# Layer 0 attention: the reciprocal softmax sum moves from the head outputs (before the output product) to the sums into X (after it)

## The chip, the cores and the metric

One Trainium2 chip, one of its cores. The metric is the device time of one execution of the whole program in microseconds (us). An execution with the hardware profiler on has a span and an own time; the others have only a time. The engines are called as the profile calls them: PE (TensorE matmul), PEld (its weight loads), DVE (VectorE), ACT (ScalarE), POOL (GpSimd), SP (SyncE, here only DMA issue).

## What is computed

Two transformer layers with modulated layer norms on x of 2 x 1024 x 256, all float32. The change touches the attention of layer 0 alone: 4 groups of 4 heads, head width 128, causal, one key and one value per group.

```python
q = einsum('bim,ghmd->bghid', x, w_aq);  k = einsum('bim,gmd->bgid', x, w_ak);  v = einsum('bim,gmd->bgid', x, w_av)
q, k = rope(q), rope(k)
s = einsum('bghid,bgjd->bghij', q * qk_mult, k * qk_mult) - 1e30 * mask
p = softmax(s, axis=-1)
o = einsum('bghij,bgjd->bghid', p, v)
r = einsum('bghid,ghdm->bim', o, w_ao)
x = x + ga * r
```

After it follow layer 0's feed-forward part, layer 1's attention (16 heads, 256 channels) and layer 1's 64 experts with 6 of them per token.

## The kernel before

The rows of x (tile X) lie in SBUF as 16 tiles of 128 rows, 8 for each of the two batches. Attention of layer 0 runs over 8 groups of work, one for each pair (g, b) of head group and batch; `group(g, b, last)` is the work of one, a loop (`Fori`) holds the pairs of g = 0, 1, 2, and g = 3 is written out behind it. Every engine walks the same table of steps, made once by `attention_steps`; the engines meet at semaphores. `copies_first` makes ACT's and DVE's versions of the table, in which a score's exponent (ACT) or maximum (DVE) is put behind the next copy of that engine. The steps, written as letter, row tile i, and head or key tile j:

- **S i.h**: PE makes the scores of row tile i and head h in one of two sco banks (L449, and L450 for the mask). DVE takes the row maximum (L915), ACT the exponent with its row sum into rsum (L722). S needs the exponent of two scores before. **N 0.h** is the same for row tile 0 of the next group.
- **T i.j**: PE turns the probabilities of 4 heads and key tile j (L488) into ptp[c % 2]; ACT (even c, L740) or DVE (odd c, L936) copies them to PTs. T i.0 needs the exponents of the whole row tile. At T i.0 DVE also makes rinv, the reciprocals of rsum (L933).
- **A i.j**: PE multiplies by the values and accumulates in OTp, all 4 heads side by side, channels on the partitions (L499).
- **R i**: the normalisation. OTp has a head's rows along the free axis, so a row's factor has to stand in every partition: PE turns rinv, broadcast over 128 columns, into mis (L511, 4 transposes), ACT copies mis to Rs (L744), and DVE multiplies OTp by Rs into OTs (L941).
- **O i**: the output product. PE adds the 4 heads' products OTs x WO into mis[:, 0:256] (L523), DVE adds that to X (L945). O i stands two row tiles behind S, at S i+2.
- **P half.m**: PE projects one head's query or the keys for one half of the rows (L434) into mis, ACT copies it (L728), POOL applies the rotary embedding (L1238 to L1244).

One PSUM bank, mis, takes R, O and P in turn. Before each of these PE waits until the one before has been read: `user` in PE's `group` remembers it (L455 to L466), and the wait is on xadd (DVE's sums into X) behind an O, on rs (ACT's copy) behind an R, on pc (ACT's copy) behind a P. A group's last steps are A 7.7 and O 7; the next group's first is S 1.0, since its row tile 0 was done by the N steps. POOL starts a group when the last xadd of the one before is there (L1253): it copies the values (L1256) and scales WO by the gate (L1263).

Of the kernel before, what the change touches and what calls it, by code (L numbers as in the profile page):

```python
# [8 lines left out]
ALU = mybir.AluOpType  # L9
# [3 lines left out]
P = 128  # L13
B, T, M = 2, 1024, 256
# [23 lines left out]
def attention_steps(np_):  # L38
# [9 lines left out]
    for i in range(TT + 1):  # L48
# [10 lines left out]
        for h in range(HG):  # L59
# [17 lines left out]
    steps.append(("O", TT - 1, 0, 0))  # L77
    return steps, turn, heads
# [27 lines left out]
NS = HG * TT  # L106

# [7 lines left out]
def program(nc, a, out):  # L115
    with ExitStack() as ctx:
# [245 lines left out]
        def _(pe):  # L362
# [61 lines left out]
            def attention(L):  # L424
                s, np_ = AT[L], NPROJ[L]

# [25 lines left out]
                def group(g, b, last):  # L452
                    n = g * B + b
                    before = n * (2 * np_) + np_
                    user = ("O", TT - 1, -1)  # L455
                    for kind, i, j, c in STEPS[L]:
                        if kind == "P" and c >= np_ and last:
                            continue
                        if kind in "ROP":
                            if user[0] == "O":  # L460
                                pe.wait_ge(s["xadd"], (n + user[2]) * TT + (user[1] + 2))
# [4 lines left out]
                            user = (kind, c if kind == "P" else i, 0)  # L466
# [40 lines left out]
                        elif kind == "R":  # L507
                            pe.wait_ge(s["rinv"], n * TT + (i + 1))
                            if L == 0:
                                for h in range(HG):  # L510
                                    last_ = tr(mis[:, h * P:(h + 1) * P], rinv[:, i % 2, h:h + 1].to_broadcast([P, P]), ident[:])  # L511
                            else:
                                for h in range(HG):
                                    last_ = mm(mis[h % 2 * 64:h % 2 * 64 + 64, h // 2 * P:(h // 2 + 1) * P],  # L514
                                               rinv[:, i % 2, h:h + 1].to_broadcast([P, 64]), ident[:], start=True, stop=True)
                            last_.then_inc(s["rt"], 1)
                        else:
# [175 lines left out]
        def _(act):  # L693
# [23 lines left out]
            def attention(L):  # L717
# [12 lines left out]
                def group(g, b, last):  # L730
                    n = g * B + b
                    before = n * (2 * np_) + np_
                    for kind, i, j, c in ACT_STEPS[L]:
# [125 lines left out]
        def _(v):  # L859
# [50 lines left out]
            def attention(L):  # L910
# [7 lines left out]
                def row_statistics(n, t):  # L918

                    v.wait_ge(s["xadd"], n * TT + (t % TT + 2))  # L920
                    ve.bn_stats(st[:, t, :], X[:, t, :]).then_inc(LNS["BD"[L]]["stats"], 1)

                def group(g, b, last=False):
                    n = g * B + b
                    for kind, i, j, c in DVE_STEPS[L]:
                        if kind == "O" and last and i:
# [519 lines left out]
```

## Time and profile before

| what | value |
|---|---|
| median of 3 runs | 2346.69 us (2343.29 to 2347.09) |
| profiled execution, own time | 2344.51 us |
| its span | 2342.7 us |
| mean granted clock of TensorE, share of full speed | 0.967 |
| PE busy over the span | 2112.8 us, 90% |
| DVE / ACT / POOL busy | 1037.6 / 895.9 / 994.9 us |
| layer 0's attention in the span | about 115 us to 1067 us |

A busy time is the union of an engine's instructions; matmuls are pipelined, so what one step of PE costs is read from its start to the start of the next. In the timeline an x4 for 128x512 or x8 for 128x256 counts two records for each float32 matmul. A bracket at a row's end gives the idle time of that engine before it and what ended it.

### The profile page before, as it was taken

To read this page: it belongs to the slowest core of one execution; us is meant where nothing else is said; L and a number is where in the kernel's file an instruction comes from. 1 tells how busy PE (TensorE), PEld (TensorE's weight loads), DVE (VectorE), ACT (ScalarE), POOL (GpSimd) and SP (SyncE) were. 2 spreads that over 40 slices of the span, in tenths; PEclk is the share of its full clock that TensorE was granted. 3 is DMA by queue.
4 is the path that set the end of the run, shared out by engine and by line. 5 is a ranking of instruction groups with operands and counts; after the bars stand their busy time and mean duration, and the time that the engine had idled before them with its cause. 6 is when DMAs were issued, how large, how long until landed. Compare 5 with 4: busy or idle time off the path is not lost.

```text
span 2342.7 us, 32168 instructions
## 1 busy us (share of the span) xinstructions
PE 2112.8 (90%) x10544; PEld 1310.2 (56%) x10544; DVE 1037.6 (44%) x2070; ACT 895.9 (38%) x2179; POOL 994.9 (42%) x841
## 2 busy tenths in 40 slices
PE   8799999999999999995699999999999996878884
PEld 5555555555555555553455555555555555866662
DVE  4533333333333333345644444434444455873334
ACT  2143433333333333344544444444444442223331
POOL 1244443444444444402455334453344502347773
PEclk9799999999999999998799999999999998999997
DMA  6000000000000000000000000000000004019996
GB/s 220 9 1 1 21 1 1 1 21 1 1 1 21 0 1 0 28 1 0 0 1 1 1 1 1 1 1 1 1 1 1 3 19 164 18 47 241 247 238 165
DMA packets 47536, 86.67 MB, mean 37 GB/s; under 512 B 7872, under 2 KB 34496, under 8 KB 46784
## 3 DMA queue, kind: packets, MB, share of 16 engines
q1 hardware_dynamic: 35136, 68.30, 8.6%
q0 software_dynamic: 12288, 16.79, 4.3%
q8 instruction: 82, 1.34, 0.2%
q14 instruction: 30, 0.25, 0.0%
HBM read 67.89 MB, written 17.17 MB: 36 GB/s over the span
## 4 chain that ended last, share of the span: by engine, by line
PE 73%; DVE 7%; issue 7%; DMA 5%; POOL 4%; ACT 2%; SPq 1%; DVEq 0%; POOLq 0%; ACTq 0%
PE sco L449 21%; PE ps L488 12%; PE ps L499 10%; PE ps L523 7%; PE ps L503 6%; PE ps L434 6%; DMA routed_sum<-big,toku 4%; PE ps L436 2%; PE ps L410 2%; POOL routed_sum L1350 2%; DVE nmax L915 1%; PE ps L514 1%; PE ps L511 1%; PE sco L450 1%; POOL big L1343 1%
## 5 line engine op out<-in xcount | busy, mean ns | idle before, releaser
L722 ACT ACTIVATE big<-sco,nmax 128x896 f32<-128x896 f32 (+7 forms) x512 | 378.3, 739 | 335.9 <-DVE nmax L915 333.0
L1238 POOL TENSOR_TENSOR rtv<-big,att 128x512 f32<-128x512 f32 (+1 forms) x134 | 170.5, 1272 | 737.7 <-ACT big L728 725.8
L936 DVE COPY PTs<-ps 128x512 f32<-128x512 f32 x288 | 199.3, 692 | 609.4 <-PE ps L488 609.4
L915 DVE TENSOR_REDUCE nmax<-sco 128x1 f32<-128x896 f32 (+7 forms) x512 | 383.5, 752 | 192.4 <-PE sco L450 190.8
L488 PE MATMUL ps<-ident,big 128*128 128x128 f32 x2304 | 344.2, 278 | 27.8 <-ACT big L722 27.8
L488 PEld LDWEIGHTS ps<-ident,big 128*128 128x128 f32 x2304 | 253.9, 141 | 199.4 <-issue 149.5
L740 ACT ACTIVATE PTs<-ps 128x512 f32<-128x512 f32 x288 | 172.0, 597 | 451.1 <-PE ps L488 449.0
L449 PE MATMUL sco<-hT,big 128*128 128x512 f32 (+3 forms) x768 | 305.9, 509 | 18.0 <-issue 16.1
L499 PE MATMUL ps<-PTs,att 128*128 128x512 f32 x576 | 299.3, 601 | 0.0
L449 PEld LDWEIGHTS sco<-hT,big 128*128 128x128 f32 x768 | 134.8, 192 | 158.1 <-issue 144.7
L449 PE MATMUL sco<-big 128*128 128x512 f32 (+3 forms) x512 | 193.7, 482 | 15.0 <-issue 14.3
L523 PE MATMUL ps<-att,OTs 128*128 128x256 f32 x768 | 188.1, 381 | 12.4 <-DVE OTs L941 12.4
L503 PE MATMUL ps<-PTs,att 128*64 128x256 f32 x1152 | 185.0, 400 | 0.2 <-POOL att L1259 0.2
L1244 POOL TENSOR_TENSOR big<-rtv 128x512 f32<-128x512 f32 (+1 forms) x134 | 171.0, 1276 | 10.5
L1242 POOL TENSOR_TENSOR rtv<-big,att 64x512 f32<-64x512 f32 (+1 forms) x134 | 170.7, 1274 | 10.5
L1240 POOL TENSOR_TENSOR rtv<-big,att 64x512 f32<-64x512 f32 (+1 forms) x134 | 170.5, 1272 | 10.5
L449 PEld LDWEIGHTS sco<-big 128*128 128x128 f32 x512 | 96.9, 195 | 121.8 <-issue 114.5
L523 PEld LDWEIGHTS ps<-att,OTs 128*128 128x128 f32 x768 | 135.9, 190 | 35.4 <-issue 13.4
L434 PE MATMUL ps<-hT,att 128*128 128x512 f32 x308 | 145.7, 595 | 7.5 <-ACT Rs L744 6.0
L728 ACT ACTIVATE big<-ps 128x512 f32<-128x512 f32 x134 | 80.0, 597 | 165.3 <-PE ps L434 127.0
L941 DVE TENSOR_TENSOR OTs<-ps,Rs 128x512 f32<-128x512 f32 (+1 forms) x128 | 71.4, 558 | 149.7 <-PE ps L499 78.3
L1350 POOL DMA_INDIRECT routed_sum<-big,toku x64 | 101.6, 1587 | 37.9 <-issue 17.4
(195 smaller groups left out, 2612.8 us busy)
## 6 DMA issues: line engine op xcount, KB each, us to landing
att<-in_we SPq DMA_DIRECT2D x64, 496.0 KB, 3.9
routed_sum<-big SPq DMA_DIRECT2D x2, 2176.0 KB, 16.1
vbig<-routed_sum SPq DMA_DIRECT2D x8, 512.0 KB, 8.0
big<-in_wmod SPq DMA_DIRECT2D x2, 1536.0 KB, 8.3
att<-in_we SPq DMA_DIRECT2D x64, 48.0 KB, 4.2
att<-in_wq SPq DMA_DIRECT2D x4, 640.0 KB, 4.1
h_rows<-big SPq DMA_DIRECT2D x17, 128.0 KB, 1.7
X<-in_x SPq DMA_DIRECT2D x1, 2048.0 KB, 12.0
```

The lines of the kernel that those rows point to most:

```text
L434: last = mm(o, WQ[:, k, m, :], hT[:, k, cols], start=(k == 0), stop=(k == KT - 1))
L449: mm(o[:, c0:c1], QT[:, j, i * P:(i + 1) * P], k_rhs, start=True, stop=(c1 < w))
L488: last_ = tr(ptp[c % 2][:, h * P:(h + 1) * P], Pr[:, i % 2, h, j * P:(j + 1) * P], ident[:])
L499: last_ = mm(OTp[:, :], Vs[:, j, :], PTs[:, c % 2, :], start=(j == 0), stop=(j == i))
L503: last_ = mm(OTp[half * 64:half * 64 + 64, 0:256], Vs[:, j, 0:KVR], pt[:, half], start=(j == 0), stop=(j == i))
L523: last_ = mm(mis[:, 0:M], OTs[:, h * P:(h + 1) * P], WO[:, h, :], start=(h == 0), stop=(h == nh - 1))
L722: af(Pr[:, i % 2, j, 0:(i + 1) * P], sco[c % 2][:, 0:(i + 1) * P], ACT.Exp, bias=nmax[:, c % 2:c % 2 + 1], accum_out=rsum[:, i % 2, j:j + ...
L740: af(PTs[:, 0, :], ptp[0][:, :], ACT.Copy).then_inc(s["ptA"], 1)
L915: ve.tensor_reduce(nmax[:, c % 2:c % 2 + 1], sco[c % 2][:, 0:(i + 1) * P], AX.X, ALU.max, negate=True).then_inc(s["nmax"], 1)
L936: ve.tensor_copy(PTs[:, 1, :], ptp[1][:, :]).then_inc(s["ptV"], 1)
L1242: gp.tensor_tensor(r[mid:P, 1, :], q[lo:mid], rope[lo:mid, 1, w], ALU.mult).then_inc(s["ropem"], 1)
L1244: gp.tensor_tensor(q[lo:P], r[lo:P, 0, :], r[lo:P, 1, :], ALU.add).then_inc(s["qk"], 1)
```

## The change

Layer 0's R step loses PE's transposes and ACT's copy; DVE's multiplication by Rs becomes a plain copy of OTp to OTs. The O step of a row tile becomes two, O i.0 for heads 0 and 1 and O i.1 for heads 2 and 3. Each has two matmuls that don't accumulate but fill mis[:, 0:256] and mis[:, 256:512]. DVE then adds each half to X in an instruction of its own, `scalar_tensor_tensor`: X = mis half * rinv[:, i % 2, h] + X, four for a row tile, each waiting for the one before. The second O of a tile stands before A i+1.1 (for tile 0 before R 1), and at the end of a group right behind the first. xadd of layer 0 counts 4 for a row tile. Layer 1 stays as it was.

```diff
@@ attention_steps
                 if step[0] == "A" and step[2] == 0 and i >= 2 and not output:
                     steps.append(("O", i - 2, 0, 0))
                     output = True
+                elif step[0] == "A" and step[2] == 1 and i >= 3 and np_ > HG:
+                    steps.append(("O", i - 2, 1, 0))
+                if step == ("R", 1, 0, 0) and np_ > HG:
+                    steps.append(("O", 0, 1, 0))
                 steps.append(step)
...
     steps.append(("O", TT - 1, 0, 0))
+    if np_ > HG:
+        steps.append(("O", TT - 1, 1, 0))
...
+XADDS, XB = (HG * TT, TT), (2 * HG + 1, 1)
@@ PE, group
-                    user = ("O", TT - 1, -1)
+                    user = ("O", TT - 1, -1, 2 if L == 0 else 1)
                     for kind, i, j, c in STEPS[L]:
-                        if kind == "P" and c >= np_ and last:
+                        if kind == "P" and c >= np_ and last or kind == "R" and L == 0:
                             continue
                         if kind in "ROP":
                             if user[0] == "O":
-                                pe.wait_ge(s["xadd"], (n + user[2]) * TT + (user[1] + 2))
+                                pe.wait_ge(s["xadd"], (n + user[2]) * XADDS[L] + (user[1] * per + (2 if L == 0 else 1) * user[3] + XB[L]))
...
-                            nh = HG if L == 0 else 2
-                            for h in range(nh):
-                                last_ = mm(mis[:, 0:M], OTs[:, h * P:(h + 1) * P], WO[:, h, :], start=(h == 0), stop=(h == nh - 1))
+                            for a in range(2):
+                                if L == 0:
+                                    h = 2 * j + a
+                                    last_ = mm(mis[:, a * M:(a + 1) * M], OTs[:, h * P:(h + 1) * P], WO[:, h, :],
+                                               start=True, stop=True)
...
@@ ACT, group
-                        elif kind == "R":
+                        elif kind == "R" and L == 1:
@@ DVE, group
                                 v.wait_ge(s["exp"], n * NS + (HG * i + HG + 2))
+                                if L == 0:
+                                    v.wait_ge(s["xadd"], n * XADDS[0] + ((i - 1) * HG + XB[0]))
                                 ve.reciprocal(rinv[:, i % 2, :], rsum[:, i % 2, :]).then_inc(s["rinv"], 1)
...
                             v.wait_ge(s["av"], n * TT + (i + 1))
-                            v.wait_ge(s["rs"], n * TT + (i + 1))
-                            w = HG * P if L == 0 else 2 * P
-                            ve.tensor_tensor(OTs[:, 0:w], OTp[:, 0:w], Rs[:, 0:w], ALU.mult).then_inc(s["ot"], 1)
+                            if L == 0:
+                                ve.tensor_copy(OTs[:, :], OTp[:, :]).then_inc(s["ot"], 1)
...
                         elif kind == "O":
-                            v.wait_ge(s["op"], n * TT + (i + 1))
                             xt = X[:, b * TT + i, :]
-                            ve.tensor_tensor(xt, mis[:, 0:M], xt, ALU.add).then_inc(s["xadd"], 1)
+                            if L == 0:
+                                v.wait_ge(s["op"], n * (2 * TT) + (2 * i + j + 1))
+                                for a in range(2):
+                                    h = 2 * j + a
+                                    v.wait_ge(s["xadd"], n * XADDS[0] + (i * HG + h + XB[0]))
+                                    ve.scalar_tensor_tensor(xt, mis[:, a * M:(a + 1) * M], rinv[:, i % 2, h:h + 1], xt,
+                                                            ALU.mult, ALU.add).then_inc(s["xadd"], 1)
```

How the table moves is seen at two places of PE, each before and after. The first is the section of score row tile 6, from the last value product of the section before to the projection P 0.1. In the kernel before, L449 and L450 are a score, L488 a T, L523 an O, L499 an A and L434 the projection; REGISTER_ALU prepares a wait's number.

```order
L449 MATMUL sco<-big 128x512
L449 MATMUL sco<-big 128x384
L450 MATMUL sco<-maskb,identb 128x128
L486 REGISTER_ALU
L488 MATMUL ps<-ident,big 128x128 x8
L523 MATMUL ps<-att,OTs 128x256 x4
L499 MATMUL ps<-PTs,att 128x512
L449 MATMUL sco<-big 128x512
L449 MATMUL sco<-big 128x384
L450 MATMUL sco<-maskb,identb 128x128
L488 MATMUL ps<-ident,big 128x128 x4
L495 REGISTER_ALU
```

Behind these rows come A 5.1, T 5.3 and the projection. In the changed kernel (L457 and L458 a score, L496 a T, L528 an O, L507 an A, L442 the projection) the same place reads:

```order
L528 MATMUL ps<-att,OTs 128x256 x2
L507 MATMUL ps<-PTs,att 128x512
L457 MATMUL sco<-big 128x512
L457 MATMUL sco<-big 128x384
L458 MATMUL sco<-maskb,identb 128x128
L496 MATMUL ps<-ident,big 128x128 x4
L469 REGISTER_ALU
L528 MATMUL ps<-att,OTs 128x256 x2
L503 REGISTER_ALU
L507 MATMUL ps<-PTs,att 128x512
L496 MATMUL ps<-ident,big 128x128 x4
L469 REGISTER_ALU
```

The second half of the output product now stands behind T 5.2, and only A 5.1 and T 5.3 lie between it and the projection that needs mis.

The second place is the end of a group on PE, in the kernel before (L511 is R 7, L499 A 7.6 and A 7.7):

```order
L499 MATMUL ps<-PTs,att 128x512
L465 REGISTER_ALU
L511 MATMUL ps<-ident,rinv 128x128 x4
L499 MATMUL ps<-PTs,att 128x512
L523 MATMUL ps<-att,OTs 128x256 x4
```

and in the changed kernel:

```order
L507 MATMUL ps<-PTs,att 128x512 x2
L473 REGISTER_ALU
L522 REGISTER_ALU
L528 MATMUL ps<-att,OTs 128x256 x2
L469 REGISTER_ALU
L528 MATMUL ps<-att,OTs 128x256 x2
L448 REGISTER_ALU
```

The transposes are gone, and the two halves of the last output product follow each other with nothing of PE between them.

## Rows read from the trace of the kernel before

**Rows 1.** Busy time by stretch: columns as in the header's order PE, PEld, DVE, ACT, POOL

```profile
115.00:350.00 235.00, 228.90 (x940) 136.03 (x941) 87.58 (x145) 91.40 (x199) 107.56 (x90) 0.99 0.02 6
```

**Rows 2.** Groups of instructions by line and shape: busy us, mean ns | idle before

```profile
L511 PE MATMUL ps<-ident,rinv 128*128 128x128 f32 x256 | 39.1, 275 | 0.0
...
L941 DVE TENSOR_TENSOR OTs<-ps,Rs 128x512 f32<-128x512 f32 x64 | 44.3, 692 | 92.1 <-PE ps L499 78.3 <-ACT Rs L744 13.8
...
L945 DVE TENSOR_TENSOR X<-ps,X 128x256 f32<-128x256 f32 x128 | 53.8, 420 | 47.9 <-PE ps L523 47.4
```

**Rows 3.** Source line L1044, DVE: duration in ns min/median/max

```profile
L1044 DVE SCALAR_TENSOR_TENSOR X<-big,t,X x16: 479/480/485, 1099.0 to 1105.0; 128x256 f32<-128x256 f32 x16
```

**Rows 4.** Timeline, from R 7 of one group to P 1.1 of the next

```profile
232.02 0.60 PE L511 MATMUL ps<-ident,rinv 128*128 128x128 f32 x4
...
232.46 1.02 PE L499 MATMUL ps<-PTs,att 128*128 128x512 f32 x2
...
233.52 0.69 DVE L941 TENSOR_TENSOR OTs<-ps,Rs 128x512 f32<-128x512 f32 x1 [1.27 <-PE ps L499]
234.35 1.97 PE L523 MATMUL ps<-att,OTs 128*128 128x256 f32 x8 [0.88 <-DVE OTs L941]
236.16 0.59 PE L449 MATMUL sco<-rtv,big 128*128 128x256 f32 x2
...
236.84 0.42 DVE L915 TENSOR_REDUCE nmax<-sco 128x1 f32<-128x256 f32 x1
...
237.92 0.70 PE L449 MATMUL sco<-rtv,big 128*128 128x256 f32 x2
...
238.51 0.60 PE L511 MATMUL ps<-ident,rinv 128*128 128x128 f32 x4
...
239.88 1.98 PE L434 MATMUL ps<-hT,att 128*128 128x512 f32 x4 [0.76 <-ACT Rs L744]
```

**Rows 5.** Timeline of DVE behind the start, dependent instructions, POOL at work from 100.26

```profile
98.99 0.69 DVE L956 TENSOR_TENSOR big<-big,att 128x512 f32<-128x512 f32 x1
99.71 0.69 DVE L957 TENSOR_TENSOR big<-big,att 64x512 f32<-64x512 f32 x1
...
101.60 1.59 POOL L1240 TENSOR_TENSOR rtv<-big,att 64x512 f32<-64x512 f32 x1
...
102.11 1.64 DVE L959 TENSOR_TENSOR big<-big 128x512 f32<-128x512 f32 x1
```

**Rows 6.** Timeline at T 7.0, behind score S 7.3

```profile
213.78 1.22 DVE L915 TENSOR_REDUCE nmax<-sco 128x1 f32<-128x1024 f32 x1
...
216.29 1.09 PE L488 MATMUL ps<-ident,big 128*128 128x128 f32 x8 [0.72 <-ACT big L722]
```

**Rows 7.** Timeline at P 1.2 of a group

```profile
246.27 0.55 DVE L915 TENSOR_REDUCE nmax<-sco 128x1 f32<-128x384 f32 x1
...
248.34 1.88 PE L434 MATMUL ps<-hT,att 128*128 128x512 f32 x4
```

**Rows 8.** Timeline at A 5.1, T 5.3 and P 0.1 of a group

```profile
182.38 1.02 PE L499 MATMUL ps<-PTs,att 128*128 128x512 f32 x2
...
183.19 1.08 DVE L915 TENSOR_REDUCE nmax<-sco 128x1 f32<-128x896 f32 x1
183.24 0.60 PE L488 MATMUL ps<-ident,big 128*128 128x128 f32 x4
183.68 1.88 PE L434 MATMUL ps<-hT,att 128*128 128x512 f32 x4
```

**Rows 9.** Timeline behind P 1.4: N 0.1, ACT's copy, A 7.1

```profile
221.96 0.38 PE L449 MATMUL sco<-rtv,big 128*128 128x128 f32 x2
222.16 0.60 ACT L728 ACTIVATE big<-ps 128x512 f32<-128x512 f32 x1 [1.12 <-PE ps L434]
...
222.24 1.08 PE L499 MATMUL ps<-PTs,att 128*128 128x512 f32 x2
```

**Rows 10.** Timeline at the loop's turn, first score of the next round

```profile
357.91 0.69 PE L449 MATMUL sco<-big 128*128 128x256 f32 x2 [1.96 <-issue]
```

More of the change, by code:

```diff
@@ L425, in attention @@
                 s, np_ = AT[L], NPROJ[L]
+                per = XADDS[L] // TT
                 def project(b, half, m, done, o=mis[:, :], open_=0):
@@ L465, in group @@
                                 pe.wait_ge(s["pc"], before + (user[1] + 1))
-                            user = (kind, c if kind == "P" else i, 0)
+                            user = (kind, c if kind == "P" else i, 0, j + 1)
                         if kind == "P":
@@ L508, in group @@
                             pe.wait_ge(s["rinv"], n * TT + (i + 1))
[L509 to L515, printed above, removed]
+                            for h in range(HG):
+                                last_ = mm(mis[h % 2 * 64:h % 2 * 64 + 64, h // 2 * P:(h // 2 + 1) * P],
+                                           rinv[:, i % 2, h:h + 1].to_broadcast([P, 64]), ident[:], start=True, stop=True)
                             last_.then_inc(s["rt"], 1)
@@ L520, in group @@
                                 pe.wait_ge(s["wos"], n + 1)
-                            nh = HG if L == 0 else 2
-                            for h in range(nh):
-                                last_ = mm(mis[:, 0:M], OTs[:, h * P:(h + 1) * P], WO[:, h, :], start=(h == 0), stop=(h == nh - 1))
+                            for a in range(2):
[3 more added lines that the diff above has]
+                                               start=True, stop=True)
+                                else:
+                                    last_ = mm(mis[:, 0:M], OTs[:, a * P:(a + 1) * P], WO[:, a, :], start=(a == 0), stop=(a == 1))
                             last_.then_inc(s["op"], 1)
@@ L918, in row_statistics @@
                 def row_statistics(n, t):
-                    v.wait_ge(s["xadd"], n * TT + (t % TT + 2))
+                    v.wait_ge(s["xadd"], n * XADDS[L] + ((t % TT + 1) * (XADDS[L] // TT) + XB[L]))
                     ve.bn_stats(st[:, t, :], X[:, t, :]).then_inc(LNS["BD"[L]]["stats"], 1)
@@ L925, in group @@
                     for kind, i, j, c in DVE_STEPS[L]:
-                        if kind == "O" and last and i:
+                        if kind == "O" and j == 0 and last and i:
                             row_statistics(n, b * TT + i - 1)
@@ L938, in group @@
                             v.wait_ge(s["av"], n * TT + (i + 1))
-                            v.wait_ge(s["rs"], n * TT + (i + 1))
-                            w = HG * P if L == 0 else 2 * P
-                            ve.tensor_tensor(OTs[:, 0:w], OTp[:, 0:w], Rs[:, 0:w], ALU.mult).then_inc(s["ot"], 1)
+                            if L == 0:
+                                ve.tensor_copy(OTs[:, :], OTp[:, :]).then_inc(s["ot"], 1)
+                            else:
+                                v.wait_ge(s["rs"], n * TT + (i + 1))
+                                w = 2 * P
+                                ve.tensor_tensor(OTs[:, 0:w], OTp[:, 0:w], Rs[:, 0:w], ALU.mult).then_inc(s["ot"], 1)
                         elif kind == "O":
-                            v.wait_ge(s["op"], n * TT + (i + 1))
                             xt = X[:, b * TT + i, :]
-                            ve.tensor_tensor(xt, mis[:, 0:M], xt, ALU.add).then_inc(s["xadd"], 1)
+                            if L == 0:
[5 more added lines that the diff above has]
+                                                            ALU.mult, ALU.add).then_inc(s["xadd"], 1)
+                            else:
+                                v.wait_ge(s["op"], n * TT + (i + 1))
+                                ve.tensor_tensor(xt, mis[:, 0:M], xt, ALU.add).then_inc(s["xadd"], 1)
                     if last:
@@ L1024, in _ @@
             attention(0)
-            v.wait_ge(AT[0]["xadd"], B * G * TT + 1)
+            v.wait_ge(AT[0]["xadd"], B * G * XADDS[0] + XB[0])
             statistics("B", rows_made=True)
@@ L1212, in _ @@
                 pool.sem_inc(s["exp"], 2)
-                pool.sem_inc(s["xadd"], 1)
+                pool.sem_inc(s["xadd"], XB[L])
             for s, k in ((s_qk1c, 2), (s_hrow, 2), (s_shf, 2), (s_zf, 1), (s_sh, 2), (s_hst[0], 16), (s_hst[1], 16), (s_ex, 1),
@@ L1252, in group @@
                     before = n * (2 * np_) + np_
-                    pool.wait_ge(s["xadd"], n * TT + 1)
+                    pool.wait_ge(s["xadd"], n * XADDS[L] + XB[L])
                     settle(pool, s_passed)
```

1 line of the change is left out of this document (added).

## The prediction

> **What bounds the kernel now.** I read the busy times by stretch first. Between 115 and 350 us, two of the eight groups of layer 0's attention, PE is busy 228.9 of 235 us, DVE 87.6 and ACT 91.4 [rows 1]. So PE's own work sets the pace, and the reader should look at two things only: how much of PE's time a step takes, and where PE stands still because DVE or ACT is not ready. The other engines have more than half of their time free, so their work counts only where PE waits for it. The timeline of one group then shows, step by step, what PE waits for. The later stages of the program don't change.
>
> **A tick for each step.** From start to start, R takes 0.44 us of PE (232.02 to 232.46) and an A 0.86 (182.38 to 183.24); T costs as R, 0.44 (183.24 to 183.68) [rows 4, 8]. O takes 1.81 us behind a wait, from 234.35 to 236.16 [rows 4]; its four equal products make a half 0.87. An instruction of DVE follows the PE step it waits for by 0.20 us (the last A ends at 232.46 + 0.86, the multiplication starts at 233.52), and PE follows DVE by 0.14 (it ends at 234.21, O starts at 234.35) [rows 4].
>
> **What goes on PE.** Eight R's in a group, 8 x 0.44 = 3.52 us. (The group of L511 has only 39.1 us busy for 256 transposes [rows 2], since ends are modelled; the distance of starts is what the next step sees, 64 x 0.44 = 28 us.) Not all of it comes back:
> - R 0 also holds up P 1.1: it starts at 238.51, and P 1.1 only at 239.88, since ACT's copy has to leave mis [rows 4]. All 1.37 us go, 0.93 more than R itself.
> - R 6 fills a wait. T 7.0 needs the exponent of the last score, the maximum before it starts at 213.78, and PE already stands 0.72 us before T 7.0 [rows 6]. Nothing comes back there; the wait becomes 0.44 longer.
> - R 7 stands between A 7.6 and A 7.7. A 7.7 needs DVE's copy of T 7.7, 0.20 + 0.69 + 0.14 = 1.03 us behind it, and A 7.6 covers 0.86. Of the 0.44, 0.17 stay.
>
> Gain in a group: 3.52 + 0.93 - 0.44 - 0.17 = **3.84 us**.
>
> **What becomes cheaper at no gain.** ACT's copies to Rs go, 64 of them; ACT was mostly waiting. DVE's multiplication, 692 ns [rows 2], becomes a copy of the same 512 columns out of PSUM, which I take at the same price. It now waits only for A, which in rows 4 was the last to come anyway.
>
> **What is added.** On DVE a 420 ns sum [rows 2] becomes four scaled sums. No row has that operation with one input in PSUM. Above stands its all-SBUF form, 480 ns for 128x256 [rows 3]; below the plain sum, 420. I take 0.48, as the row scalar is the only difference between the two. Each waits for the one before it: dependent instructions leave 0.03 us (98.99 + 0.69 to 99.71) [rows 5]. A pair takes 0.48 + 0.03 + 0.48 = 0.99 us, and the next user of mis can start 0.20 + 0.99 + 0.14 = **1.33 us** behind the half product, if DVE is free. With four sums of 0.48 for one of 0.42, DVE has 1.5 us more for each of 64 tiles, 96 us; it has 147 us free in 235 [rows 1], so this costs only where PE stands behind it. These are the places, in order in a group:
> - **P 1.2** behind O 0.0. DVE is at the maximum of S 2.0 until 246.82, so mis is free at 246.82 + 0.99 + 0.14 = 247.95. PE would be there 0.87 (the half that comes later) before 248.34, at 247.47 [rows 7]. Wait 0.48.
> - **P 0.4** behind O 3.1. Only A 4.1 lies between, 0.86. Wait 1.33 - 0.86 = 0.47.
> - **P 0.1** behind O 4.1. T 5.2 comes 0.87 earlier, as the first O is halved, and so does the maximum of S 6.1, now 182.32 to 183.40; the pair stands behind it on DVE, and mis is free at 183.40 + 0.99 + 0.14 = 184.53. PE is there at 183.68 as before, behind A 5.1 and T 5.3 [rows 8]. Wait 0.85.
> - **P 0.3** behind O 5.1 and **P 1.4** behind O 6.0 have the same form, with 2.16 and 1.30 us of PE between; together I take 0.15.
> - **O 6.1** behind P 1.4. It needs ACT's copy, 222.16 + 0.60 + 0.14 = 222.90, and N 0.1 covers PE only to 222.24 [rows 9]. Wait 0.66.
> - **The end of the group.** O 7.1 stands right behind O 7.0 and waits the whole 1.33. Where the next group follows without a loop's turn, DVE is also still at the second pair when S 1.0 is done: the pair ends at 234.35 + 0.87 + 1.33 + 0.87 + 0.20 + 0.99 = 238.61, where the maximum started at 236.84; that is 1.77 late, 0.4 more than S 1.0 itself, and S 1.2 at 237.92 hangs on that exponent [rows 4]. Half of the groups end so: 0.2 on average.
>
> Loss in a group: 0.48 + 0.47 + 0.85 + 0.15 + 0.66 + 1.33 + 0.20 = **4.14 us**. The other second halves (O 0.1, O 1.1, O 2.1) have no projection close behind them and cost nothing; what hides their sums is two or more PE steps each, and without that cover each would cost up to 1.33. POOL's copy of the values starts about 2 us later at a group's start, before A 0.0 needs it; this too I take at nothing, since P 1.1 alone lasts 1.7 us ahead of A 0.0.
>
> **The sum.** Eight groups, 8 x (4.14 - 3.84) = +2.4 us. The last pair stands at the end of the attention with nothing beside it, 0.99 - 0.42 = +0.6. At the three turns of the loop PE stands 1.96 us before S 1.0 [rows 10]; DVE has its turn behind the second pair now, later than PE, and I bound that between 0 and 1 us for each and take +1.5 in all. Together +4.5 us. The profiled execution has 2344.5 us (span 2342.7 and 1.8 around it), so it would be 2349.0; the median of the runs lies 2.2 above it, and my forecast for a median is 2346.7 + 4.5 = **2351**. About 0.2%, 4.7 us, is what a measurement of this kernel can tell from no change: large terms of both signs that nearly cancel.
>
> **The rivals.**
> - **The sums collide with POOL (slower).** A sum of two SBUF tensors that takes 0.69 us takes 1.64 when POOL works beside it, whose own instruction grows to 1.59 [rows 5]. The scaled sum reads X and the row scalar from SBUF. If the scalar counts as a second input, P 1.2 is where it decides, as POOL applies the rotary embedding there: two sums x 0.95 x 8 groups = +15 us, 2366. It decides as soon as a scaled sum at that place lasts over 0.6 us. Against it: the plain sum, with one SBUF input, averages 420 ns over 128 places [rows 2]. The Trainium skill, SBUF — State Buffer, section "SBUF: two separate sides", states that a VectorE instruction with two SBUF inputs and a GpSimd instruction exclude each other; by that rule, the trace agrees for the all-SBUF sums. The skill's page DVE: scalar operands, raw-bit mode, write accounting and state across instructions, section "Scalar operands", states that a pointer scalar does not take up the second tensor stream; by that the sum stays at +4.5. I give it 1 in 10.
> - **The waits for mis are not extra (faster).** If DVE takes the sums ahead of what I placed before them, or PE would have stood later anyway as it does before T 7.0, the four waits of the projections go: (0.48 + 0.47 + 0.85 + 0.15) x 8 = 15.6 us less, 2335. For it: one such absorbing wait is seen [rows 6]. Against it: all four lie before scores that were not waiting. Chance 0.17.
> - **DVE's sequencer adds to each pair (slower).** The order of DVE shows register work ahead of many of the waits. If each pair costs 0.1 us more, the seven places give 0.1 x 7 x 8 = +5.6, 2357. Nothing in the rows prices it. Chance 0.23.
> - **My forecast**, within a few us of +4.5: 0.5.
>
> **How the numbers follow.** The forecast's half splits around its value: about 0.35 below the bound of 4.7 counted from the old median, 0.15 above it. Of the sequencer's 0.23, 0.05 stays within. Of the faster case 0.15 is faster by over 0.2%, 0.02 within; small errors in my own terms (0.06 us at seven places in eight groups, with sums of 0.42, is 7 us for the 0.12 of a pair) give 0.04 more to faster, taken from the forecast. Collision 0.10 is slower. That makes slower 0.43, within 0.38, faster 0.19. The range goes from 2340, which cuts off the better part of the faster case, to 2366, where the collision lies: some 0.2 left out. Of the forecast alone the range is 2344 to 2356.
>
> **What would show it.** In the changed kernel's profile: no transposes of rinv in layer 0 and P 1.1 right behind S 1.2; scaled sums of 0.48 us with 0.03 between the two of a pair; PE idle before P 0.1, P 0.4, P 1.2 and O 7.1 with the scaled sum as its releaser, and before O 6.1 with ACT's copy; PE's idle time before T 7.0 up by 0.44; DVE busy up by about 96 us and ACT down by 38. Wrong would be: scaled sums far over 0.5 us (collision), PE's standing before S 1.2 or before a T grown by more than 0.5 (DVE as the bound of the exponents), or no idle time before the projections (faster case).

## The result, and the profile after

| | before | changed |
|---|---|---|
| median, lowest to highest, us | 2345.23, 2343.29 to 2347.09 (4 runs) | 2360.51, 2357.22 to 2361.67 (4 runs) |
| ratio, 95% interval | | 1.0061, 1.0045 to 1.0077 |
| profiled execution, own time / span | 2344.51 / 2342.7 | 2359.77 / 2357.6 |
| mean granted clock of TensorE | 0.967 | 0.961 |

The kernel is 15 us slower. The engines' part of the page of the changed kernel (busy us, share, instructions):

```profile
PE 2110.6 (90%) x10288; PEld 1287.3 (55%) x10288; DVE 1126.3 (48%) x2262; ACT 864.9 (37%) x2115; POOL 995.1 (42%) x841
```

DVE has 89 us more than before and ACT 31 less; PE has hardly less, though 256 transposes are gone. By stretch (columns as in [rows 1]; the column behind the five engines is the granted clock), the two groups of [rows 1] and one end of a group in each layer:

```profile
115.00:350.00 235.00, 225.43 (x883) 129.28 (x884) 107.80 (x189) 83.96 (x184) 108.55 (x91) 0.99 0.02 6
602.40:609.20 6.80, 5.02 (x15) 3.44 (x16) 1.45 (x5) 1.62 (x5) 3.76 (x5) 0.51 0.02 5
1380.60:1387.40 6.80, 5.25 (x21) 3.52 (x21) 1.36 (x4) 1.68 (x6) 1.77 (x3) 0.51 0.01 2
```

PE is no longer the pace everywhere: its idle time in two groups rose from 6.1 to 9.6 us. And in the two short stretches TensorE is granted half its clock, 1.2 GHz for 2.4.

**The waits.** The scaled sum in the source view of DVE (ns, min/median/max) and in the page's groups:

```profile
L962 DVE SCALAR_TENSOR_TENSOR X<-ps,rinv,X x256: 466/484/485, 125.0 to 1075.7; 128x256 f32<-128x256 f32 x128
L962 DVE SCALAR_TENSOR_TENSOR X<-ps,rinv,X 128x256 f32<-128x256 f32 x256 | 123.1, 481 | 50.8 <-PE ps L528 45.5
```

It takes 484 ns, and at most 485 at every place, POOL at work or not. The waits of PE in layer 0's attention (us, count, longest) show the projections (L442) behind it, and the output products (L528) behind it and behind ACT's copy:

```profile
PEld ps L442 <- DVE X L962: 17.8, 27, 1.2
PEld ps L528 <- DVE X L962: 11.0, 7, 1.6
PEld ps L528 <- ACT big L736: 7.9, 15, 0.6
```

Three of the places in the timeline (start, duration in us; in brackets the engine's idle time and what ended it). P 0.1, to be read against [rows 8]:

```profile
179.57 1.08 DVE L923 TENSOR_REDUCE nmax<-sco 128x1 f32<-128x896 f32 x1
180.49 0.60 PE L496 MATMUL ps<-ident,big 128*128 128x128 f32 x4
180.57 0.99 DVE L962 SCALAR_TENSOR_TENSOR X<-ps,rinv,X 128x256 f32<-128x256 f32 x2
181.62 1.98 PE L442 MATMUL ps<-hT,att 128*128 128x512 f32 x4 [0.53 <-DVE X L962]
```

T 5.3 (180.49) is the last work of PE before the projection. DVE makes a maximum first, then the pair, and PE starts 0.06 us behind the pair's end. From start to start the step before is 1.13 us where T costs 0.44: PE stands 0.69. T 7.0, against [rows 6], and O 6.1, against [rows 9]:

```profile
214.05 1.09 PE L496 MATMUL ps<-ident,big 128*128 128x128 f32 x8 [0.97 <-ACT big L730]
...
219.13 0.60 ACT L736 ACTIVATE big<-ps 128x512 f32<-128x512 f32 x1 [1.19 <-PE ps L442]
219.78 1.13 PE L528 MATMUL ps<-att,OTs 128*128 128x256 f32 x4 [0.41 <-ACT big L736]
```

The end of a group at which the loop turns, against [rows 4] and [rows 10]:

```profile
353.06 1.13 PE L528 MATMUL ps<-att,OTs 128*128 128x256 f32 x4 [0.78 <-DVE OTs L950]
354.32 1.00 DVE L962 SCALAR_TENSOR_TENSOR X<-ps,rinv,X 128x256 f32<-128x256 f32 x2 [1.31 <-PE ps L528]
355.38 1.13 PE L528 MATMUL ps<-att,OTs 128*128 128x256 f32 x4 [1.19 <-DVE X L962]
356.64 1.00 DVE L962 SCALAR_TENSOR_TENSOR X<-ps,rinv,X 128x256 f32<-128x256 f32 x2 [1.31 <-PE ps L528]
359.29 0.69 PE L457 MATMUL sco<-big 128*128 128x256 f32 x2 [2.77 <-issue]
359.87 1.14 PE L457 MATMUL sco<-big 128*128 128x256 f32 x2
```

Read it downwards: the first half, its pair of sums, the second half 2.32 us behind the first (0.87 of work, 1.45 of standing), then 2.77 us before the next score, where [rows 10] have 1.96. The score at 359.87 has 1.14 us for the same 128x256 x2 that took 0.69 just before: here the clock has fallen.

**The clock.** From each trace I add up the stretches at 0.5 in the two attentions. Before: 3.4 us in layer 0 and 6.8 in layer 1. Changed: 17.1 and 17.1. The same kernel run again: 17.1 and 13.7, in part at other ends of groups. All of them begin at the end of a group, between its last output products and the first scores of the next. The price shows in layer 1, whose code is the same: from its first value product to its last it takes 762.8 us before and 766.8 changed, 4.0 us for 10.3 us more at half clock, 0.39 us each. The layer's other traces in which it keeps its loop lie near: from 761.4 us with 3.4 at half clock (e4, below) to 770.8 with 23.9 (e3), a straight line through nine of the ten gives 0.42 (the tenth, e1, is spoken of at the end). Every run lists its granted clock and span, and 2 x (1 - clock) x span is its time at half clock; over 61 runs of the kernel before (clock 0.962 to 0.969), a straight line through these gives 0.39 too (correlation 0.82).

**Where the 15 us are.** Layer 1's first projection starts at 1152.6 before and 1162.7 changed: +10.1 by then. Layer 1's attention adds the 4.0, and what lies around it +0.8.

### The profile page after: what moved, and what is told of

Read it like the earlier page. It is cut to its first block, busy times and chain, and to the rows that moved or that the text cites. A ratio compares the mean times of both kernels' runs of the same rounds, so it can differ in the third digit from the quotient of the medians.

```text
span 2357.6 us, 31912 instructions
## 1 busy us (share of the span) xinstructions
PE 2110.6 (90%) x10288; PEld 1287.3 (55%) x10288; DVE 1126.3 (48%) x2262; ACT 864.9 (37%) x2115; POOL 995.1 (42%) x841
## 4 chain that ended last, share of the span: by engine, by line
PE 72%; DVE 9%; issue 8%; DMA 5%; POOL 3%; ACT 2%; SPq 1%; DVEq 0%; ACTq 0%; POOLq 0%
PE sco L457 21%; PE ps L496 11%; PE ps L507 10%; PE ps L511 6%; PE ps L442 6%; PE ps L528 5%; DMA routed_sum<-big,toku 3%; PE ps L444 3%; PE ps L531 2%; PE ps L417 2%; POOL routed_sum L1371 2%; DVE nmax L923 2%; DVE X L962 1%; PE ps L518 1%; POOL big L1364 1%
## 5 line engine op out<-in xcount | busy, mean ns | idle before, releaser
L496 PE MATMUL ps<-ident,big 128*128 128x128 f32 x2304 | 344.8, 278 | 29.8 <-ACT big L730 29.8
L496 PEld LDWEIGHTS ps<-ident,big 128*128 128x128 f32 x2304 | 254.4, 142 | 201.8 <-issue 152.8
L457 PE MATMUL sco<-hT,big 128*128 128x512 f32 (+3 forms) x768 | 308.2, 512 | 18.6 <-issue 16.7
L507 PE MATMUL ps<-PTs,att 128*128 128x512 f32 x576 | 296.0, 604 | 0.0
L457 PEld LDWEIGHTS sco<-hT,big 128*128 128x128 f32 x768 | 135.9, 194 | 159.5 <-issue 146.7
L457 PE MATMUL sco<-big 128*128 128x512 f32 (+3 forms) x512 | 194.8, 485 | 17.1 <-issue 16.0
L511 PE MATMUL ps<-PTs,att 128*64 128x256 f32 x1152 | 185.3, 400 | 0.0
L457 PEld LDWEIGHTS sco<-big 128*128 128x128 f32 x512 | 97.3, 196 | 123.8 <-issue 114.5
L442 PE MATMUL ps<-hT,att 128*128 128x512 f32 x308 | 149.3, 607 | 9.3 <-DVE X L962 7.4
L528 PE MATMUL ps<-att,OTs 128*128 128x256 f32 x512 | 137.2, 391 | 18.6 <-DVE X L962 9.3
L962 DVE SCALAR_TENSOR_TENSOR X<-ps,rinv,X 128x256 f32<-128x256 f32 x256 | 123.1, 481 | 50.8 <-PE ps L528 45.5
L507 PEld LDWEIGHTS ps<-PTs,att 128*128 128x128 f32 x576 | 94.3, 190 | 38.5 <-issue 13.9
```

The lines of the kernel that those rows point to most:

```text
L442: last = mm(o, WQ[:, k, m, :], hT[:, k, cols], start=(k == 0), stop=(k == KT - 1))
L457: mm(o[:, c0:c1], QT[:, j, i * P:(i + 1) * P], k_rhs, start=True, stop=(c1 < w))
L496: last_ = tr(ptp[c % 2][:, h * P:(h + 1) * P], Pr[:, i % 2, h, j * P:(j + 1) * P], ident[:])
L507: last_ = mm(OTp[:, :], Vs[:, j, :], PTs[:, c % 2, :], start=(j == 0), stop=(j == i))
L511: last_ = mm(OTp[half * 64:half * 64 + 64, 0:256], Vs[:, j, 0:KVR], pt[:, half], start=(j == 0), stop=(j == i))
L528: last_ = mm(mis[:, a * M:(a + 1) * M], OTs[:, h * P:(h + 1) * P], WO[:, h, :], start=True, stop=True)
```

## The experiments

Each kernel was timed beside the kernel before. A number "standing" is my sum, over layer 0's attention, of PE's time from start to start of its steps less what the step costs by the prediction's ticks: 53.5 us before, 90.0 changed.

**Is it only the loss of R that helps? (e1)** The kernel before without R in layer 0 (ACT's copy to Rs goes too), so the attention there stays unnormalised:

```diff
-                        if kind == "P" and c >= np_ and last:
+                        if kind == "P" and c >= np_ and last or kind == "R" and L == 0:
...
-                            v.wait_ge(s["rs"], n * TT + (i + 1))
-                            w = HG * P if L == 0 else 2 * P
-                            ve.tensor_tensor(OTs[:, 0:w], OTp[:, 0:w], Rs[:, 0:w], ALU.mult).then_inc(s["ot"], 1)
+                            if L == 0:
+                                ve.tensor_copy(OTs[:, :], OTp[:, :]).then_inc(s["ot"], 1)
```

> The kernel before without R in layer 0 (no transposes, no copy to Rs, DVE copies OTp to OTs), output product and sum as before; the attention of layer 0 stays unnormalised. It prices what the change takes away. My terms (R 0.44 us of PE eight times a group, 0.93 more at P 1.1, less 0.44 at T 7.0 and 0.17 at A 7.7) give 8 x 3.84 = 31 us less than before, about 2315. Rival, the time of R is mostly cover for other waits: half of that or less, 2330 or more. No new half-clock stretches of PE are expected by either.

2322.07 us, ratio 0.9899 (0.987 to 0.9929). Layer 1's first projection starts 27.3 us earlier. The gain is there, so the output product's side gives it all back and more. The total fell by less than the 31 us expected, and the expectation on the clock missed: the two attentions have 6.8 and 13.7 us at half clock against 3.4 and 6.8, some 4 us by the price above.

**The end of a group (e2).** In the changed kernel the last half goes to OTp's bank, which is free there, and waits for no sum; DVE's last pair reads it from there:

```diff
-                        if kind in "ROP":
+                        if kind in "ROP" and not (L == 0 and kind == "O" and i == TT - 1 and j == 1):
...
+                            bank = OTp if L == 0 and i == TT - 1 and j == 1 else mis
-                                    last_ = mm(mis[:, a * M:(a + 1) * M], OTs[:, h * P:(h + 1) * P], WO[:, h, :],
+                                    last_ = mm(bank[:, a * M:(a + 1) * M], OTs[:, h * P:(h + 1) * P], WO[:, h, :],
```

> The changed kernel, but the group's last half product (O 7.1) goes to OTp instead of mis, so PE does not wait for the first pair of sums there. Theory A (the wait itself, 1.45 us by the trace of the changed kernel, is the whole cost of the group's end): 8 x 1.45 = 12 us less than the changed kernel, 2349. Theory B (the longer standstill at the group's end also brings PE's granted clock down for 3 to 7 us in several groups, which costs more than the wait): the half-clock stretches in layer 0's attention go back from 17 us to about 3, and the time falls by 12 + 7 = 19 us or more, 2341 or less. Theory C (the stretches in layer 1 depend on where its loop turns fall and not on layer 0): layer 1's attention keeps or loses its added stretches without a relation to this edit.

2344.18 us, 0.9994 (0.9977 to 1.0012): 16 us below the changed kernel. Its turn of the loop in the timeline:

```profile
351.98 1.99 PE L529 MATMUL ps<-att,OTs 128*128 128x256 f32 x8 [0.78 <-DVE OTs L951]
353.24 2.04 DVE L964 SCALAR_TENSOR_TENSOR X<-ps,rinv,X 128x256 f32<-128x256 f32 x4 [1.31 <-PE ps L529]
355.78 0.69 PE L457 MATMUL sco<-big 128*128 128x256 f32 x2 [1.81 <-issue]
```

The wait at O 7.1 is gone, and the standing before the score is back at 1.81. Standing falls only from 90.0 to 77.5, since a part of the wait moves to S 1.2, which hangs on DVE's maximum behind four sums: at an end without a turn it stands 0.98 us (0.81 in the changed kernel, 0.30 before), at the two turns 1.4 and 1.6 (0.4). The half clock in the two attentions falls from 34.2 to 20.5 us (layer 0 alone from 17.1 to 6.8), and the granted clock of the ten runs, median 0.966, is that of the kernel before. The fall of 16 us lies between what theories A and B had: more than the wait, less than 19.

**The price of the second sum (e3).** One scaled sum for each half, heads 1 and 3 left out of X:

```diff
-                                for a in range(2):
-                                    h = 2 * j + a
+                                h = 2 * j
...
-                                    ve.scalar_tensor_tensor(xt, mis[:, a * M:(a + 1) * M], rinv[:, i % 2, h:h + 1], xt,
-                                                            ALU.mult, ALU.add).then_inc(s["xadd"], 1)
+                                ve.scalar_tensor_tensor(xt, mis[:, 0:M], rinv[:, i % 2, h:h + 1], xt,
+                                                        ALU.mult, ALU.add).then_inc(s["xadd"], 2)
```

> The changed kernel with one scaled sum for each half instead of two; heads 1 and 3 are left out of X. If the waits of PE behind mis are the length of DVE's pair, each shrinks by 0.48 + 0.03: P 0.4, P 0.1 and O 7.1 by 0.5, P 1.2 to nothing (0.32); about 1.8 us a group, 15 us, and some more if half-clock stretches go: 2338 to 2346. Rival (DVE's added 96 us sit on the chain of maxima and exponents): as DVE gets half of them back, waits before S and T would shrink too and it falls by more than 25 us. Rival (the sequencer's work at each wait is the cost, not the sums): under 5 us.

2341.95 us, 0.9992 (0.9974 to 1.001). PE stands 1.00 us before O 7.1 instead of 1.45, 0.18 before P 0.1 instead of 0.69, 0 before P 1.2. The waits are the pair's. It stood 17.5 us less and is 18.6 us faster than the changed kernel, at the same low clock of 0.960. So the standing was regained and the clock wasn't: a wait of 1.00 us at the group's end goes with as low a clock as one of 1.45.

**A wait at the end of a group alone (e4).** The kernel before, where behind O 7 DVE adds mis x 0 to X twice and PE waits for that:

```diff
+                            if L == 0 and i == TT - 1:
+                                pe.wait_ge(s["late"], n * 2 + 3)
...
+                            if L == 0 and i == TT - 1:
...
+                                for a in range(2):
+                                    v.wait_ge(s["late"], n * 2 + (a + 1))
+                                    ve.scalar_tensor_tensor(xt, mis[:, 0:M], 0.0, xt, ALU.mult, ALU.add).then_inc(s["late"], 1)
```

> The kernel before with only a longer standstill at the end of each group of layer 0: behind the sum into X, DVE adds mis x 0 to the row tile twice (chained, no effect on the result), and PE waits for the second before the next group. The wait is 0.20 + 0.42 + 0.03 + 0.48 + 0.03 + 0.48 + 0.14 = 1.78 us. Theory A (only the wait counts): 8 x 1.78 = +14 us on before, 2360. Theory B (PE's clock falls after such a standstill): more half-clock stretches in layer 0's attention than the 3 us of before, and the time rises by 18 us or more, 2363 or more.

2366.76 us, 1.0096 (1.0067 to 1.0126), the granted clock 0.963 to 0.964 against 0.966, and 13.6 us at half clock in layer 0's attention against 3.4: theory B, though more of the surplus is standing. At an end without a turn PE stands 1.85 us before the score, where it stood 0.08; at a turn:

```profile
353.81 0.59 PE L523 MATMUL ps<-att,OTs 128*128 128x256 f32 x2
...
359.49 1.22 PE L449 MATMUL sco<-big 128*128 128x256 f32 x2 [5.09 <-issue]
```

That is 5.3 us of standing at the first turn and 5.7 at the second, where the kernel before has 2.2: 3.1 and 3.5 more, not 1.8. The surplus, 1.4 and 1.8, is near the 1.73 us of the product that PE did during its turn before. So the turn on PE runs beside matmuls that are already handed over, and a wait ahead of it takes this cover away. The changed kernel fits: only a half is queued behind its wait, 0.87 of 1.73, and its turns stand 3.04 and 3.08 us (3.35 and 3.03 in its second trace, e8) against 2.20 and 2.18.

**Other places for the halves (e5).** e2's kernel, where the second halves of tiles 1 to 5 stand one step earlier, before T i+1.2 instead of before A i+1.1, and that of tile 6 one step later, before A 7.2:

```diff
-                elif step[0] == "A" and step[2] == 1 and i >= 3 and np_ > HG:
+                elif step[:1] + step[2:3] == (("A", 2) if i == TT else ("T", 2)) and i >= 3 and np_ > HG:
```

> The changed kernel with O 7.1 in OTp as in e2, and the second halves of tiles 1 to 5 one step earlier (before T i+1.2, so that T and A lie between them and the projection, and DVE sums before it copies T) and that of tile 6 later (before A 7.2, behind ACT's copy of P 1.4). If PE's waits behind mis are set by these distances, P 0.4 (0.58), P 0.1 (0.69) and O 6.1 (0.58) go to 0.1 or less: 1.7 us in each of seven groups, 12 us below e2, about 2332. Rival (waits move to the next step, as A i.2 then stands behind the later copy of T i.2): within 4 us of e2, 2340 to 2348.

2335.61 us, 0.9964 (0.9952 to 0.9976): faster than before. The same place, P 0.1:

```profile
180.15 1.08 PE L529 MATMUL ps<-att,OTs 128*128 128x256 f32 x4
...
181.36 1.00 DVE L964 SCALAR_TENSOR_TENSOR X<-ps,rinv,X 128x256 f32<-128x256 f32 x2
182.37 0.60 PE L496 MATMUL ps<-ident,big 128*128 128x128 f32 x4
182.81 1.88 PE L442 MATMUL ps<-hT,att 128*128 128x512 f32 x4
```

The projection has no bracket: PE doesn't stand. With the half product ahead of T 5.2, PE has T 5.2, A 5.1 and T 5.3 to do until the bank must be free, where it had the last two. P 0.1 and O 6.1 cost nothing now, P 0.4 0.05 or 0.24 us, and a new wait of 0.33 us stands before A 6.2. The gain over e2 is 8.6 us where 12 were expected.

**The loops (e6, e7, e9, e10).** Layer 0's rounds written out, in the kernel before (e6) and the changed one (e7), then both layers' (e9, e10). The edit in e9, the same for each engine:

```diff
-                with pe.Fori(0, G - 1) as g:
+                for g in range(G - 1):
```

> The kernel before with the rounds of layer 0's loop written out, so no turns there. Theory B (the clock falls behind the long standstill of a group's end with a turn in it): the 2 us before S 1.0 go at two turns, and the one half-clock stretch of layer 0's attention too; layer 0 about 6 us shorter. Layer 1's loop stays, and its stretches with it. Rival (fetching more code costs as much as the turns): no shorter.

> The changed kernel with the rounds of layer 0's loop written out. Theory B in the form that only standstills with a turn in them bring the clock down: no half-clock stretch is left in layer 0's attention, and it gets shorter by 2 x 2.9 us of standing and some 6 us of clock, 12 us in all, and comes to 1 to 5 us over e6. Rival (the 1.05 + 1.45 us of standing at the end of a group are enough by themselves): stretches stay, and it remains 10 us above e6.

> The kernel before with the loops of both attention layers written out. Layer 0 as in e6 (6 us shorter). Layer 1's attention has two turns too; if they bring its half-clock stretches (6.8 us in the profiled execution of before), it gets shorter by 2 x 2.8 us of standing and about 3 us of clock, in all about 8: 2331. Rival (layer 1's stretches come from elsewhere): they stay, and only the standing goes: 2334 or more.

> The changed kernel with both loops written out. If the share of the loss that fell into layer 1 (4 us in the first profiled pair) comes from the clock behind the turns of layer 1's loop, layer 1's attention lasts as long as in e9, within 1 us, with no stretches, and the difference to e9 is that of e7 to e6 without it: 8 to 11 us, all of it before layer 1. Rival (something in layer 1 itself got slower): layer 1 still 3 us or more longer than in e9.

| kernel | median us | ratio | 95% interval | half clock, layer 0 / 1, us |
|---|---|---|---|---|
| e6, before, layer 0 | 2339.05 | 0.998 | 0.9966 to 0.9995 | 0 / 6.8 |
| e7, changed, layer 0 | 2349.73 | 1.0018 | 1.0004 to 1.0032 | 6.8 / 6.8 |
| e9, before, both | 2326.13 | 0.9925 | 0.9905 to 0.9945 | 0 / 0 |
| e10, changed, both | 2337.89 | 0.997 | 0.9958 to 0.9982 | 3.4 / 0 |

With the loops written out the kernel before gets shorter, about as expected or more (e6, e9), so fetching more code doesn't eat the gain. e7 is a miss for the first reading and fits its rival: 6.8 us at half clock stay in layer 0 without any turn, and it remains 10.7 us above e6. So a turn isn't needed for the clock to fall; the waits at the end of a group are enough. One such end of e7, where the score takes 1.06 us and not 0.69 right behind the last half product:

```profile
595.32 1.10 PE L528 MATMUL ps<-att,OTs 128*128 128x256 f32 x4 [0.87 <-DVE OTs L960]
597.52 1.66 PE L528 MATMUL ps<-att,OTs 128*128 128x256 f32 x4 [1.10 <-DVE X L972]
598.97 1.06 PE L457 MATMUL sco<-big 128*128 128x256 f32 x2
```

e10 is 11.8 us above e9, where 8 to 11 were expected.

Layer 1's attention by stretch, of e9:

```profile
1173.60:1928.00 754.40, 730.92 (x4171) 415.19 (x4170) 338.47 (x596) 335.97 (x764) 309.85 (x257) 1.00 0.01 2
```

and of e10:

```profile
1179.00:1933.10 754.10, 730.55 (x4170) 415.14 (x4170) 338.48 (x596) 335.50 (x763) 311.02 (x258) 1.00 0.01 2
```

From its first value product to its last it takes 754.1 us in both, to 0.02 us, and in e11 too. So nothing of the change reaches layer 1 but, if anything, through its turns and the clock there. In layer 0, e7 stands 33.1 us more than e6, e10 31.8 more than e9, and both have R's 28.0 less: +5.1 and +3.8, of which half clock is some 2.7 and 1.3.

**Is the low clock the kernel's or one run's? (e8)** The changed kernel once more, with nothing edited.

> The changed kernel once more, as it is, for a second profiled execution. If the half-clock stretches of a kernel are set by its program, they stand at the same turns and group ends with the same lengths; if they depend on how an execution happens to lie against something else on the chip, they stand at other ends of groups, or are longer or shorter, in layer 1 too. Its time is 2357 to 2362 by the runs so far.

2358.31 us, 1.0062 (1.0042 to 1.0083), granted clock 0.960 to 0.963. All eight runs of the changed kernel lie at 0.959 to 0.963, the 61 of the kernel before at 0.962 to 0.969: that there is more half clock is the kernel's. At which ends it stands is not: the two traces of the changed kernel have it in part at different ends of groups (below).

**The best version (e11).** e5, both layers' loops written out, and DVE's maximum of S 2.0 put behind the sums of O 0.0, for P 1.2:

```diff
+        late = held == ("S", 2, 0, 2 * HG) and odd and ("O", 0, 1, 0) in steps
+        if late and (step[0] == "T" and step[2] == 0 or step[0] == "O"):
+            order.append(step)
+            continue
```

> e5 (last half product in OTp, second halves moved) with both loops written out, and DVE's maximum of S 2.0 behind the sums of O 0.0, to take P 1.2's wait of 0.32. By the sum: e5's 2336, less 14 for the loops, less 8 x 0.32 = 2.6: about 2320, faster than every other kernel. Rival (the later maximum of S 2.0 holds up S 2.2): no more than e5 less 14, and a new wait before S 2.2 or T 2.0.

2314.55 us, 0.9877 (0.9859 to 0.9895): faster than both kernels, 29 us below the one before by the ratio, and 5 below the expected 2320. P 1.2 stands 0.12 us instead of 0.32, and S 2.2 no longer than in e5 (0.10).

**All of them in one account.** For each kernel: the change in standing, with the excess of half clock (0.39 us each) taken out of it, less 28.0 where R is gone, and with the last sums at layer 0's end; the clock, from the median time at half clock of its runs against the 159 us of the kernel before; and -6.0 where layer 1's loop is written out (762.8 - 754.1, less 0.39 x 6.8). Beside it the measured difference, the ratio times 2345.

| kernel | standing | clock | layer 1 loop | sum | measured, 95% |
|---|---|---|---|---|---|
| changed | +3.8 | +11.5 | | +15.3 | +14.3 (10.6 to 18.1) |
| e8, again | +4.6 | +8.6 | | +13.2 | +14.5 (9.8 to 19.5) |
| e1 | -31.0 | +3.9 | | -27.1 | -23.7 (-30.5 to -16.7) |
| e2 | -4.7 | 0 | | -4.7 | -1.4 (-5.4 to 2.8) |
| e3 | -13.0 | +10.8 | | -2.2 | -1.9 (-6.1 to 2.3) |
| e4 | +15.2 | +6.1 | | +21.3 | +22.5 (15.7 to 29.5) |
| e5 | -11.9 | +1.6 | | -10.3 | -8.4 (-11.3 to -5.6) |
| e6 | -5.4 | -1.9 | | -7.3 | -4.7 (-8.0 to -1.2) |
| e7 | -2.4 | +4.7 | | +2.3 | +4.2 (0.9 to 7.5) |
| e9 | -5.0 | -7.7 | -6.0 | -18.7 | -17.6 (-22.3 to -12.9) |
| e10 | -1.9 | +0.8 | -6.0 | -7.1 | -7.0 (-9.8 to -4.2) |
| e11 | -20.0 | -2.6 | -6.0 | -28.6 | -28.8 (-33.1 to -24.6) |

Each sum lies inside its interval. Without the clock's column eight of the twelve would lie outside (changed, e8, e1, e3, e4, e5, e7, e9). Beside e9 to e11 the kernel before had 155 us at half clock, not 159; taken from that, their sums are 1.8 higher and still inside. The standing comes from one execution, so 2 or 3 us of a row are not to be explained.

## Why the prediction was right in the waits and wrong in the sum

The time fell inside the range, 9.5 us above the forecast, and that it fell inside is luck. The forecast's own range was 2344 to 2356; the whole range went up to 2366 for a collision with POOL that didn't happen. "Slower" had the largest chance, 0.43, but on the sequencer, the collision and the upper part of the forecast; the clock, which made most of the loss, had none of it. The waits were found, and their sum agrees: +4.5 predicted, +3.8 and +4.6 in the account. A part of this agreement is chance too. The named waits came to some 5 us less than predicted: most are smaller, and P 0.4, P 0.1 and O 6.1 stand in seven groups and not in eight, since the last group has no projections to make for a next one. Steps that the prediction doesn't name, such as O 0.1 (0.15 us) and S 2.2, N 0.0 and A 7.1 (0.1 each), stand some 5 us more in all. What was missing is the clock.

| step of the prediction | predicted us | measured us |
|---|---|---|
| R 0 holds up P 1.1 (gain) | 0.93 | 0.82 |
| T 7.0's wait takes R 6's gain | 0.44 | 0.25 |
| P 1.2 | 0.48 | 0.31 |
| P 0.4 | 0.47 | 0.49 and 0.68 in the loop, 0.40 without |
| P 0.1 | 0.85 | 0.69 |
| P 0.3 and P 1.4 | 0.15 | 0 |
| O 6.1 | 0.66 | 0.58 |
| O 7.1 | 1.33 | 1.45 in the loop, 1.33 without |
| S 1.2, ends without a turn | 0.40 | 0.51 |
| a loop's turn | 0.50, three times | 0.86, twice |
| price of a scaled sum / a pair | 0.48 / 0.99 | 0.484 / 0.99 |

- **The step that failed** is the sum itself: it adds PE's steps and standings as if the clock stayed as it was, and has no term for TensorE's clock. "The later stages of the program don't change" went the same way, as far as one pair of traces shows. The view that would have shown it was read for PE's busy time alone: [rows 1] have a granted clock of 0.99, not 1, and the mean was 0.967. A longer standing at the end of a group was priced as so much time of its own; here the clock also fell more often: 17.1 us at half clock in layer 0's attention in both traces, against 3.4, and e2 without that wait has 6.8. By the price of 0.39 the clock makes +11.5 and +8.6 us in the two timings; in the first trace 4.0 of it lie in a layer that the change doesn't touch.
- **The loop's turn** was given to the wrong engine. I bound it by DVE's turn behind the second pair. e2 and e4 show that it is PE's own turn, and that what counts is how many matmuls are handed over behind the last wait. The term, +1.5 in all, is nearly the measured 2 x 0.86 = 1.7, since one miss made up for another: PE stands at the two turns between rounds and not at the way out of the loop (0.10 us there).
- **Collision with POOL**: false. The longest of 256 scaled sums took 485 ns. The Trainium skill, DVE: scalar operands, raw-bit mode, write accounting and state across instructions, section "Scalar operands", has a pointer scalar leave the second tensor stream free; by that rule, the trace agrees. That the 2366 of this rival lies near the measured time has nothing to do with it.
- **The waits are not extra**: false for P 1.2, P 0.4 and P 0.1, true for P 0.3 and P 1.4, where I had 0.15 in all.
- **DVE's sequencer**: true in part. In the loop, O 7.1 stands 0.12 us longer than with rounds written out, and P 0.4 0.09 or 0.28. Over the six groups of the loop that is 0.7 + 1.1, about 2 us, a third of what that rival had; the written-out kernels show nothing of it.
- **DVE and ACT**: up 89 us where I had 96, down 31 where I had 38. Neither bounds anything by its sum.

**What stays open.** What decides at which end of a group the clock falls: two executions of the same kernel had it at 359.9, 602.2, 725.1, 967.5 us and at 362.5, 482.0, 608.3, 727.8, 970.1. Open too is what a standstill must be like for it: e3's, 0.45 us shorter, didn't help, and e1, with nothing added to the end of a group, is at 0.963 to 0.967. In layer 1 I have one trace for most kernels (3.4 to 23.9 us at half clock where its loop remains), so the 4.0 us there are of that execution. That they come from the change is not shown: e7, the changed kernel with only layer 0's loop written out, has the 6.8 us of the kernel before there, and e2 and e5, with a mean clock near that of before, have 13.7 and 17.1. Only the granted clock of all runs says that the kernel's total is systematic. e1 is the one trace off the line in layer 1, 6.7 us longer than before for 6.9 us more at half clock; I don't know why. What follows layer 1's attention, the experts above all, took 393 to 402 us in the traces, and that wasn't followed.

## What to carry to other kernels

When a change splits one product into parts that must follow each other through one bank, price each part's place by what PE has left to do until the bank is read; then look first for another bank, or for a place with more of PE's work before that, which here (e5, mostly one step earlier) turned +15 us into -8. Put no wait behind the last long product before a loop's turn: the products handed over there hide the turn. And where a change lengthens a standstill of TensorE that is already the longest of its stage, read the granted clock around it and count the steps behind it at both levels, in later stages too.

## What the hardware showed that was not expected

- **The granted clock falls behind short standstills, and not each time.** Before, a stretch at 0.50 lies at 599.9, right behind a turn of the loop; in the changed kernel the one at 602.2 is twice as long. The kernel before:

```profile
599.90:603.30 3.40, 3.40 (x15) 2.67 (x14) 1.12 (x4) 1.62 (x5) 2.01 (x3) 0.50 0.02 5
```

PE had stood 2.2 us before the score there; in the changed kernel it stands 1.05, 1.45 and 3.08 us between a few products at this place, and the clock is at 1.2 GHz before the last of these is over. In e9 and in e11 no such stretch is left in either attention. The Trainium skill, TensorE: Matmul & The Clock Gate, section "Loop structure matters more than you think", has the loop nest decide whether matmuls keep the full clock. By that rule, e9 against the kernel before agrees, 0 us at half clock against 10.2; but e7 and e10, with the turns gone and the waits for the sums left, still have 6.8 and 3.4 in layer 0.
- **A microsecond at half clock costs 0.39 us here** (0.42 by layer 1's traces), not 0.5, though PE is busy 90% of the time: in such a stretch PE also stands. That slower matmuls fill waits which were there at full clock would explain it, but no run tests that.
- **A turn of the loop costs PE about 2.2 us of standing** behind a product of 1.73 us that still runs during it, 3.0 to 3.4 behind a half and 5.3 to 5.7 behind a wait with nothing queued, of which 1.8 is that wait.
- **DVE's turn and register work** show as 0.1 to 0.3 us, and only where PE waits for DVE right then.
